# Splitting the first half of the block-diagonal q load between SyncE's queue and ScalarE's queue

## The chip, the cores and the metric

The kernel runs on one core of one Trainium2 chip. The metric is the device time of one execution in microseconds (us): a median over runs. The engines are TensorE (PE, with its weight loads as PEld), VectorE (DVE), ScalarE (ACT), GpSimd (POOL) and SyncE (SP). SyncE computes nothing here: it waits on semaphores and issues DMAs. ScalarE computes and also issues DMAs, from its own queue.

## The reference, cut to what matters

One decoder layer on 16 sequences of 256 tokens, 512 features. The change touches the first attention, in which every token attends over its own heads: 16 query groups against 32 key halves, not over other tokens.

```python
def _L0_attn_ref(x, Wq, Wk, Wv, Wo, bo, lq1, lq2, lk1, lk2):
    q = _split_qk(x @ Wq.T, b, n) * SCALE
    k = _split_qk(x @ Wk.T, b, n)
    v = (x @ Wv.T).reshape(b, n, H, 2 * D).transpose(0, 2, 1, 3)
    att = softmax(nan_to_num(einsum('bnqd,bnkd->bnqk', q, k)))
    diff = att[:, :, :H, :H] - lam * att[:, :, H:, H:]
    out = einsum('bnah,bhnd->bnad', diff, v)
    out = out * rsqrt(mean(out * out, axis=-1) + EPS) * (1.0 - LAM_INIT)
    return out.reshape(b, n, DIM) @ Wo.T + bo

x = _layernorm(x + _L0_attn_ref(x, ...))
x = _layernorm(x + _L0_xattn_ref(x, ctx, ctx, decay))   # a decayed scan over the sequence
x = _layernorm(x + _L0_ffn_ref(x, W_fc, W_proj))        # ternary weights, squared relu, rms norm
```

## The kernel before, in words

The 4096 tokens are cut into 8 blocks of 512 (`NSB`, index `i`). Phase A (`phase_a`, lines 312 to 323) runs bodies 0 to 7, one per block, in the first 475 us or so; bodies 2 to 5 sit in a hardware loop and compute their addresses and semaphore values in registers, bodies 0, 1, 6 and 7 are written out. Phase B runs the rest of the layer over the same blocks. Each engine has its program; they meet in semaphores alone, and each engine and each DMA queue takes its work in the order in which it is written.

Body `i` of phase A holds three blocks at once: the projections of block `i`, the scores and softmax of block `i-1`, and the product with v of block `i-2`.

- **Projections.** TensorE makes twelve chunks `n` = 0 to 11 of block `i` (`project`, line 533; 0 to 3 are q, 4 to 7 k, 8 to 11 v). ScalarE copies each chunk out of PSUM (`f_copy`, line 813: lines 820 and 822) and at once issues its DMA to a DRAM scratch (lines 827 and 829: `q_scr`, `k_scr`, `v_scr`). `f_sb` has three buffers, so `f_copy(n)` first waits until chunk `n-3` has landed. A chunk is 256 KB; a chunk of v is written in 1024 runs of 256 bytes.
- **Loads for the scores.** SyncE reads k back as `k2` (1 MB, line 372) and q as `qbd`, a block-diagonal layout of eight lanes (line 367, eight DMAs of 64 KB, each 256 runs of 256 bytes). A half `s` of q is loaded at a time: the first half by `first_half_load(i)` (line 382) late in body `i`, the second by `second_half_load(i)` in body `i+1`.
- **Scores.** TensorE makes four quarters `c` of the scores of block `i-1` (`scores`, line 550, matmuls of line 562), behind projection chunks 0, 1, 6 and 8. Quarter 0 waits for the first half of q and for k2, quarter 2 for the second half.
- **Softmax.** VectorE takes a quarter from PSUM (`soft_first`, line 1013), ScalarE makes its exponentials (`exps`, line 834), VectorE sums and scales (`soft_second`, line 1041 first). After the last quarter VectorE turns the result into `dt` (line 1067), and SyncE lays it out as `dbd` (line 397).
- **Ternary weights.** Each body also makes one slice of both ffn weights: SyncE loads `w_in` (lines 416 and 412), ScalarE takes `w_abs` and `w_sign` (lines 847 and 851), GpSimd multiplies, SyncE writes the slice back (line 420). The second slice's `w_sign(i, 1)` follows `f_copy(10)` on ScalarE.

SyncE's order in a body is: load of x for the next block (line 406), `dbd`, write and load of `w_in`, second half of q, v, write and load of `w_in`, first half of q (`k2_load`, then eight `q_load` DMAs), and then in body 0 the two 1 MB writes of `wo_hi` and `wo_lo` (line 349), in bodies 2 to 7 the 1 MB write of `o_sb` (line 402). ScalarE's order late in a body is: `f_copy(8)`, `exps(i-1, 2)`, `f_copy(9)`, `w_abs(i, 1)`, `f_copy(10)`, `w_sign(i, 1)`, `f_copy(11)`, `exps(i-1, 3)`, and then `f_copy(0)` of the next body.

Of the kernel before, what the change touches and what calls it, by code (L numbers as in the profile page):

```python
# [36 lines left out]
H = 16  # L37
HD = D // H
QD = HD // 2
LANES = P // H  # L40
G = SB // LANES
# [18 lines left out]
def at(i, per, k):  # L60

    return i * per + k


def lane_slot(t):

    return (t % 4) * 2 + t // 4


def later(i):  # L70

    return not (isinstance(i, int) and i == 0)


def program(nc, x_in, xt_in, ctx_in, w_qkvo, bo, lq1, lq2, lk1, lk2, decay, fc_in, proj_in, out):
    x_t = x_in.rearrange("b s d -> (b s) d").rearrange("(i t p) d -> i p t d", i=NSB, p=P)
    out_t = out.rearrange("b s d -> (b s) d").rearrange("(i t p) d -> i p t d", i=NSB, p=P)
    q_scr = nc.dram_tensor("q_scr", [NSB, D, SB], F32, kind="Internal").ap()
# [7 lines left out]
    with ExitStack() as stack:  # L86
        def sem(name):
            return stack.enter_context(nc.semaphore(name))
# [11 lines left out]
        def sb(r, name, shape, dt):  # L100
            size = int(np.prod(shape[1:])) * (2 if dt == BF16 else 4)
            where = spot[r]
            spot[r] += (size + 31) // 32 * 32
            return nc.alloc_sbuf_tensor_at(name, shape, dt, offset=where)
# [40 lines left out]
        qbd = sb("y", "qbd", [P, LANES, H, G], F32)  # L145
# [54 lines left out]
        zeroed = sem("zeroed")  # L200
# [6 lines left out]
        f_wr = [sem(f"f_wr{n}") for n in range(3)]  # L207
        qbd_ld = sem("qbd_ld")
        k2_ld, v2_ld, dbd_ld = sem("k2_ld"), sem("v2_ld"), sem("dbd_ld")
        d_tr, o_wr = sem("d_tr"), sem("o_wr")  # L210
        s_ps = sem("s_ps")
# [132 lines left out]
        def _(sp):  # L344
# [6 lines left out]
            def hold(*waits):  # L351


                for n, (signal, value) in enumerate(waits):
                    if n and not isinstance(value, int):
                        sp.sem_inc(passed, 1)
                    sp.wait_ge(signal, value)
                if not isinstance(waits[-1][1], int):
                    sp.sem_inc(passed, 1)

            def f_written(i, chunks):

                return [(f_wr[n % 3], at(i, 64, 16 * (n // 3 + 1))) for n in chunks]

            def q_load(i, s):
                for t in range(LANES):
                    sp.dma_start(qbd[H * t:H * (t + 1), lane_slot(t), :, :],  # L367
                                 q_scr[i, s * 256:(s + 1) * 256, t * G:(t + 1) * G]
                                 .rearrange("(d a) g -> d a g", a=H)).then_inc(qbd_ld, 16)

            def k2_load(i):
                sp.dma_start(k2[:], k_scr[i].rearrange("t (d h) g -> (t d) h g", h=2 * H)).then_inc(k2_ld, 16)
# [9 lines left out]
            def first_half_load(i):  # L382

                hold(*([(s_ps, at(i, 16, 0))] if later(i) else [(zeroed, 2)]),
                     *f_written(i, (0, 1, 5, 6, 7)))
                k2_load(i)
                q_load(i, 0)

            def second_half_load(i):
                hold((s_ps, at(i, 16, 8)), *f_written(i, (2, 3)))  # L390
                q_load(i, 1)
# [48 lines left out]
            def body(i, par, do_2, do_1):  # L440
                if later(i) and not (isinstance(i, int) and i == NSB - 1):
                    x_load(i + 1, 1 - par)
                if do_2:
                    dbd_load(i - 2)
                if later(i):
                    w_write(i - 1, 1)
                    w_load(i, 0)
                if do_1:
                    second_half_load(i - 1)
                if do_1:  # L450
                    v2_load(i - 1)
                w_write(i, 0)
                w_load(i, 1)
                first_half_load(i)
                if not later(i):
                    wo_write()
                if do_2:
                    o_write(i - 2)
# [332 lines left out]
        def _(act):  # L791
            def w_upper(m, k):
                if m == 0:
                    act.wait_ge((*wq_part, wraw_ld[0])[k], 16)
                elif k == 0:
                    act.wait_ge(wraw_ld[m], 16)
                nc.scalar.activation(weight_part(m, k, wh, 0), weight_raw(m)[:, k, :], ACT.Copy,
                                     scale=QSCALE if m == 0 else 1.0).then_inc(wtr_hi, 1)

            def x_upper(i, par, k):  # L800
                if not later(i):
                    act.wait_ge((*x_part, xa_ld)[k], 16)
                elif k == 0:
                    act.wait_ge(xa_ld, at(i, 16, 16))
                nc.scalar.activation(xth[:, par, k, :], x_raw[:, par, k, :], ACT.Copy).then_inc(xt_hi, 1)  # L805
# [7 lines left out]
            def f_copy(i, n):  # L813
                act.wait_ge(f_ps, at(i, 12, n + 1))
                if n >= 3 or later(i):

                    act.wait_ge(f_wr[n % 3], at(i, 64, 16 * (n // 3)))
                rows = slice((n % 4) * P, (n % 4 + 1) * P)
                if n < 8:
                    nc.scalar.activation(f_sb[:, n % 3, :], ps_f[:, n % 2, :], ACT.Copy).then_inc(f_ev, 1)  # L820
                else:
                    nc.scalar.activation(f_sb[:, n % 3, :].rearrange("p (l m g) -> p l m g", l=LANES, m=4),
                                         ps_f[:, n % 2, :].rearrange("p (m l g) -> p l m g", l=LANES, m=4),
                                         ACT.Copy).then_inc(f_ev, 1)
                act.wait_ge(f_ev, at(i, 12, n + 1))
                if n < 4:
                    act.dma_start(q_scr[i, rows, :], f_sb[:, n % 3, :]).then_inc(f_wr[n % 3], 16)
                else:
                    act.dma_start((k_scr, v_scr)[n // 8][i, :, rows, :].rearrange("t f g -> f t g"),
                                  f_sb[:, n % 3, :].rearrange("p (t g) -> p t g", g=G)).then_inc(f_wr[n % 3], 16)  # L830

            def exps(i, c):
                act.wait_ge(s_sub, at(i, 4, c + 1))
                nc.scalar.activation(sc[:, c % 2, :, :], sc[:, c % 2, :, :], ACT.Exp).then_inc(s_exp, 1)

            def mixed(i, c):
                act.wait_ge(av_cp, at(i, 4, c + 1))
                if c >= 1:
                    act.wait_ge(o_red, at(i, 4, c))
                nc.scalar.activation(o_sq[:].rearrange("p (j g e) -> p j g e", j=4, e=HD),  # L840
                                     o_chunk(c).rearrange("p e j g -> p j g e"), ACT.Square).then_inc(av_sq, 1)

            def w_abs(i, u):
                act.wait_ge(wt_ld, at(i, 32, 16 * (u + 1)))
                if u or later(i):
                    act.wait_ge(wt_qs, at(i, 4, 2 * u))
                nc.scalar.activation(w_b[:], w_in[:], ACT.Abs).then_inc(wt_b, 1)

            def w_sign(i, u):
                act.wait_ge(wt_b, at(i, 2, u + 1))  # L850
                nc.scalar.activation(w_in[:], w_in[:], ACT.Sign).then_inc(wt_sg, 1)

            def body(i, par, do_2, do_1):
                for n in range(12):
                    f_copy(i, n)
                    if not later(i) and n < 8:
                        w_upper(2 + n // 4, n % 4)
                    if do_1 and n in (1, 3, 8, 11):
                        exps(i - 1, (1, 3, 8, 11).index(n))
                    if n == 2:  # L860
                        w_abs(i, 0)
                        w_sign(i, 0)
                    if do_2 and n in (4, 5, 6):
                        mixed(i - 2, n - 4)
                    if do_2 and n == 6:
                        mixed(i - 2, 3)
                    if n == 7 and not (isinstance(i, int) and i == NSB - 1):
                        for k in range(KC):
                            x_upper(i + 1, 1 - par, k)
                    if n == 9:  # L870
                        w_abs(i, 1)
                    if n == 10:
                        w_sign(i, 1)
                if not later(i):
                    act.wait_ge(lam_step, 2)
                    nc.scalar.activation(lexp[:], lsum[:], ACT.Exp).then_inc(lam_exp, 1)

            phase_a(act, body)


# [38 lines left out]
            def hidden_square(i, j):  # L919
# [5 lines left out]
                nc.scalar.activation(h_sq[:, j % 2, :], h_sb[:, j % 4, :], ACT.Square).then_inc(hq_done, 1)  # L925

            exps(NSB - 1, 0)
            exps(NSB - 1, 1)
            mixed(NSB - 2, 0)
            mixed(NSB - 2, 1)  # L930
# [545 lines left out]
```

## Time and profile before

| | |
|---|---|
| median of 3 runs | 1148.79 us (1144.92 to 1149.48) |
| the profiled execution, its own time | 1146.96 us |
| its span, first to last instruction | 1145.1 us |
| PE busy | 1042.4 us (91%) |
| DVE busy | 932.2 us (81%) |
| ACT busy | 566.3 us (49%) |
| SyncE's DMA queue q1 | 113.57 MB |
| ScalarE's DMA queue q10 | 25.17 MB |
| q loads `qbd<-q_scr` | 128 DMAs of 64 KB, median 4.2 us from issue to landing |

The page gives busy time per engine, the DMA queues, and the chain of work that ended last, followed back from the last instruction. Times in the rows below are microseconds from the start of the span; a row's first number is its start and its second its length, unless the group says otherwise. A bracket at the end of a row is the engine's idle time ahead of it and what ended it.

### The profile page before, as it was taken

The numbers are of one execution on the slowest core, as the hardware profiler recorded it, in microseconds if no ns is written. First come the engines' busy times: TensorE is split into PE (matmuls) and PEld (weight loads), VectorE is DVE, ScalarE is ACT, GpSimd is POOL, SyncE is SP. The second block draws the span as 40 slices with busy tenths as digits, with TensorE's granted clock in tenths as the row PEclk, the third lists the DMA queues.
The fourth block names the chain that finished last, engine by engine and source line by source line (L and its number), as shares of the span: only waits on it lengthen the run. The fifth ranks groups of instructions, "written<-read, shape, count | busy, mean of one in ns | idle before, by whom it ended". The sixth has DMA issues, their size and how long they took to land.

```text
span 1145.1 us, 20366 instructions
## 1 busy us (share of the span) xinstructions
PE 1042.4 (91%) x7008; PEld 823.3 (72%) x7008; DVE 932.2 (81%) x1668; ACT 566.3 (49%) x866; POOL 242.7 (21%) x237
## 2 busy tenths in 40 slices
PE   6999999999999997545898999999999999999994
PEld 5777666667667775434687888888888888888883
DVE  4579898888989999997677896987979969798555
ACT  5342424243333342411656566566665766656672
POOL 5312433425252525052122002020020100200000
PEclk9999999999999998666999999999999999999998
DMA  7887686959696867897041410413014112110010
GB/s 280 273 202 185 137 247 128 254 124 247 138 239 148 207 149 201 228 235 261 1 110 38 111 38 0 110 37 73 37 37 110 37 55 55 37 38 1 1 37 37
DMA packets 166535, 139.71 MB, mean 122 GB/s; under 512 B 139968, under 2 KB 139968, under 8 KB 160576
## 3 DMA queue, kind: packets, MB, share of 16 engines
q1 hardware_dynamic: 95296, 113.57, 36.1%
q10 hardware_dynamic: 71168, 25.17, 8.8%
q8 instruction: 47, 0.77, 0.3%
q14 instruction: 24, 0.20, 0.1%
HBM read 82.09 MB, written 52.43 MB: 117 GB/s over the span
## 4 chain that ended last, share of the span: by engine, by line
PE 56%; DVE 16%; SPq 8%; ACT 6%; DMA 6%; issue 5%; ACTq 1%; POOL 1%; DVEq 0%; POOLq 0%
PE ps_f L699 19%; PE ps_s L715 17%; PE ps_o L651 6%; PE ps_f L545 6%; PE ps_s L562 3%; SPq L397 3%; SPq L465 3%; DMA w_scr<-w_in 2%; DVE row_sum L1041 2%; DMA w_in<-in_fc_turned 2%; DVE st L1054 1%; DVE xtl L991 1%; DVE o_sb L1076 1%; SPq L367 1%; ACT xth L805 1%
## 5 line engine op out<-in xcount | busy, mean ns | idle before, releaser
L699 PE MATMUL ps_f<-x2h,w 128*128 128x512 f32 x512 | 204.3, 399 | 1.8 <-DVE x2l L1224 1.6
L699 PE MATMUL ps_f<-x2l,w 128*128 128x512 f32 x512 | 200.7, 392 | 0.0
L715 PE MATMUL ps_s<-w,hh 128*128 128x512 f32 x500 | 196.8, 394 | 2.0 <-DVE o_sb L1076 2.0
L715 PE MATMUL ps_s<-w,hl 128*128 128x512 f32 x500 | 195.0, 390 | 0.0
L1232 DVE TENSOR_TENSOR hl<-h_sb,hh 128x512 fp32r<-128x512 f32 x128 | 96.1, 751 | 101.1 <-ACT hh L917 101.0
L545 PE MATMUL ps_f<-xth,wh 128*128 128x512 f32 x376 | 155.4, 413 | 3.9 <-issue 2.1
L545 PE MATMUL ps_f<-xtl,wh 128*128 128x512 f32 x376 | 146.8, 391 | 0.0
L545 PE MATMUL ps_f<-xth,wl 128*128 128x512 f32 x376 | 146.8, 391 | 0.0
L1421 POOL TENSOR_TENSOR xb<-xb,bob 128x512 f32<-128x512 f32 x32 | 49.2, 1569 | 441.8 <-DMA xb<-in_x 441.8
L562 PE MATMUL ps_s<-qbd,k 128*32 128x128 f32 x2048 | 124.8, 411 | 9.3 <-DMA qbd<-q_scr 9.3
L907 ACT ACTIVATE r_sb<-ps_f 128x512 f32<-128x512 f32 x128 | 75.4, 589 | 87.2 <-PE ps_f L699 87.1
L562 PEld LDWEIGHTS ps_s<-qbd,k 128*32 128x32 f32 x2048 | 82.9, 147 | 46.0 <-issue 9.5
L925 ACT ACTIVATE h_sq<-h_sb 128x512 f32<-128x512 f32 x128 | 79.3, 620 | 71.8 <-DVE h_acc L1243 71.8
L699 PEld LDWEIGHTS ps_f<-x2h,w 128*128 128x128 f32 x512 | 96.9, 189 | 22.5 <-issue 1.9
L699 PEld LDWEIGHTS ps_f<-x2l,w 128*128 128x128 f32 x512 | 96.8, 189 | 19.3
L715 PEld LDWEIGHTS ps_s<-w,hh 128*128 128x128 f32 x500 | 93.9, 188 | 21.4 <-issue 2.4
L715 PEld LDWEIGHTS ps_s<-w,hl 128*128 128x128 f32 x500 | 93.9, 188 | 19.0
L1402 POOL TENSOR_TENSOR w_in<-w_in,gscale 128x512 f32<-128x512 f32 x32 | 52.9, 1652 | 221.9 <-DVE gscale L1103 207.9
L545 PEld LDWEIGHTS ps_f<-xth,wh 128*128 128x128 f32 x376 | 70.8, 188 | 31.1 <-issue 15.0
L820 ACT ACTIVATE f_sb<-ps_f 128x512 f32<-128x512 f32 x64 | 38.3, 599 | 102.5 <-PE ps_f L545 92.7
L913 ACT ACTIVATE h_sb<-r_sb 128x512 f32<-128x512 f32 x128 | 80.9, 632 | 6.4 <-ACT r_sb L907 2.8
L1243 DVE TENSOR_TENSOR h_acc<-h_acc,h_sq 128x512 f32<-128x512 f32 x112 | 83.3, 743 | 0.1
(143 smaller groups left out, 1832.1 us busy)
## 6 DMA issues: line engine op xcount, KB each, us to landing
q_scr<-f_sb ACTq DMA_DIRECT2D x32, 256.0 KB, 4.0
k_scr<-f_sb ACTq DMA_DIRECT2D x32, 256.0 KB, 2.8
w_scr<-w_in SPq DMA_DIRECT2D x16, 512.0 KB, 5.6
k<-k_scr SPq DMA_DIRECT2D x8, 1024.0 KB, 8.2
qbd<-q_scr SPq DMA_DIRECT2D x128, 64.0 KB, 4.2
v_scr<-f_sb ACTq DMA_DIRECT2D x32, 256.0 KB, 5.6
v<-v_scr SPq DMA_DIRECT2D x64, 128.0 KB, 5.5
o_scr<-o_sb SPq DMA_DIRECT2D x8, 1024.0 KB, 5.6
```

The lines of the kernel that those rows point to most:

```text
L545: last = nc.tensor.matmul(ps_f[:, n % 2, :], w[:, n // 4, k, cols], xx[:, par, k, :], start=(k == 0 and xx is xth and w is wh), stop=(k == ...
L562: last = nc.tensor.matmul(ps_s[32 * j:32 * (j + 1), 2 * (c % 2) + gq // 4, (gq % 4) * P:(gq % 4 + 1) * P], k2[:, :, g], qbd[:, :, :, g].re ...
L651: last = nc.tensor.matmul(proj_bank(i, t), a[:, k, rows], w[:, k, :], start=(k == 0 and w is woh and a is oth), stop=(k == KC - 1 and a is ...
L699: last = nc.tensor.matmul(ps_f[:, j % 2, :], w1[:, j // 2, k, (j % 2) * P:(j % 2 + 1) * P], xx[:, k, :], start=(k == 0 and xx is x2h), sto ...
L715: last = nc.tensor.matmul(ps_s[:, t, :], a[:, j % 4, t * P:(t + 1) * P], w2[:, j, :], start=(j == 0 and a is hh), stop=(j == HC - 1 and a ...
L907: nc.scalar.activation(r_sb[:], ps_f[:, j % 2, :], ACT.Relu).then_inc(r_done, 1)
L913: nc.scalar.activation(h_sb[:, j % 4, :], r_sb[:], ACT.Square).then_inc(h_done, 1)
L925: nc.scalar.activation(h_sq[:, j % 2, :], h_sb[:, j % 4, :], ACT.Square).then_inc(hq_done, 1)
L1232: nc.vector.tensor_tensor(hl[:, j % 4, :], h_sb[:, j % 4, :], hh[:, j % 4, :].bitcast(F32), ALU.subtract).then_inc(hl_done, 1)
L1243: nc.vector.tensor_tensor(h_acc[:], h_sq[:, 0, :] if j == 1 else h_acc[:], h_sq[:, j % 2, :], ALU.add).then_inc(ha_done, 1)
L1402: nc.gpsimd.tensor_tensor(w_in[:, half(r)], w_in[:, half(r)], gscale[:, half(r)], ALU.mult).then_inc(wt_md, 1)
L1421: nc.gpsimd.tensor_tensor(xb[:, t, :], xb[:, t, :], bob[:], ALU.add).then_inc(xb_bias, 1)
```

## The change

The first half of q is no longer loaded by eight DMAs behind k2 on SyncE's queue. The four even lanes stay on SyncE and go in front of k2. The four odd lanes are issued by ScalarE behind `w_sign(i, 1)`, in front of `f_copy(11)`, with the waits that SyncE had made for them: the last scores of the block before (in body 0 the zeroed buffer) and the landed chunks of q. The second half of q stays as it was. The semaphore `qbd_ld` still counts all eight lanes.

```diff
-            def q_load(i, s):
-                for t in range(LANES):
+            def q_load(i, s, lanes=range(LANES)):
+                for t in lanes:
                     sp.dma_start(qbd[H * t:H * (t + 1), lane_slot(t), :, :],
...
                      *f_written(i, (0, 1, 5, 6, 7)))
+                q_load(i, 0, range(0, LANES, 2))
                 k2_load(i)
-                q_load(i, 0)
...
+            def q_odd_lanes(i):
+                act.wait_ge(s_ps, at(i, 16, 0)) if later(i) else act.wait_ge(zeroed, 2)
+                for n in range(2):
+                    act.wait_ge(f_wr[n], at(i, 64, 48))
+                for t in range(1, LANES, 2):
+                    act.dma_start(qbd[H * t:H * (t + 1), lane_slot(t), :, :],
+                                  q_scr[i, 0:256, t * G:(t + 1) * G]
+                                  .rearrange("(d a) g -> d a g", a=H)).then_inc(qbd_ld, 16)
...
                     if n == 10:
                         w_sign(i, 1)
+                        q_odd_lanes(i)
```

## Rows read from the trace of the kernel before

**Rows 1.** The page, busy us of each engine, share and instructions
```profile
PE 1042.4 (91%) x7008; PEld 823.3 (72%) x7008; DVE 932.2 (81%) x1668; ACT 566.3 (49%) x866; POOL 242.7 (21%) x237
```

**Rows 2.** Chain that ended last, 15 to 130 us: start, length, what
```profile
44.65 4.60 DMA qbd<-q_scr
49.30 3.92 PE ps_s L562 x64
...
78.25 2.96 PE ps_f L545 x12
```

**Rows 3.** The same chain in 200 to 235 us, from body 3 to 4
```profile
216.78 1.14 DVE row_sum L1041
...
227.54 4.54 DMA w_scr<-w_in
```

**Rows 4.** The same chain at the end of phase A
```profile
444.31 0.61 ACT f_sb L822
445.37 1.07 ACT sc L834
```

**Rows 5.** Timeline of PE, quarter 0 of the scores, four of eight
```profile
49.30 3.92 PE L562 MATMUL ps_s<-qbd,k 128*32 128x128 f32 x64 [0.89 <-DMA qbd<-q_scr]
...
158.53 3.92 PE L562 MATMUL ps_s<-qbd,k 128*32 128x128 f32 x64 [1.92 <-DMA qbd<-q_scr]
...
217.62 3.92 PE L562 MATMUL ps_s<-qbd,k 128*32 128x128 f32 x64
...
446.74 7.61 PE L562 MATMUL ps_s<-qbd,k 128*32 128x128 f32 x128 [2.46 <-DMA qbd<-q_scr]
```

**Rows 6.** Timeline of SyncE's queue, end of body 0
```profile
38.01 7.25 SPq L367 DMA_DIRECT2D qbd<-q_scr  x8
...
46.43 1.26 SPq L406 DMA_DIRECT2D x_raw<-in_x_turned  x1
```

**Rows 7.** Timeline of ScalarE and its queue, from body 0 to body 1
```profile
43.16 2.38 ACTq L829 DMA_DIRECT2D v_scr<-f_sb  x1
45.89 1.06 ACT L851 ACTIVATE w_in<-w_in 128x1024 f32<-128x1024 f32 x1 [2.77 <-issue]
...
48.92 0.63 ACT L820 ACTIVATE f_sb<-ps_f 128x512 f32<-128x512 f32 x1 [0.43 <-DMA v_scr<-f_sb]
...
57.81 0.62 ACT L820 ACTIVATE f_sb<-ps_f 128x512 f32<-128x512 f32 x1 [8.27 <-DMA v_scr<-f_sb]
```

**Rows 8.** Line 367, second half in body 4: issue ns, starts; landing
```profile
L367 SPq DMA_DIRECT2D qbd<-q_scr x8: 563/564/664, 233.3 to 238.7; - x8
...
DMA to landing us min/median/max: 2.6/2.9/3.7
```

**Rows 9.** The same line behind the loop, 456 to 461 us
```profile
L367 SPq DMA_DIRECT2D qbd<-q_scr x8: 589/608/617, 456.0 to 460.6; - x8
```

**Rows 10.** Line 829, landing of v chunk 11 issued at 47.86 and 154.55
```profile
DMA to landing us min/median/max: 12.0/12.0/12.0
...
DMA to landing us min/median/max: 4.9/4.9/4.9
```

**Rows 11.** Timeline of ScalarE late in body 3: w_sign, f_copy(11), exps
```profile
210.52 1.06 ACT L851 ACTIVATE w_in<-w_in 128x1024 f32<-128x1024 f32 x1 [0.54 <-ACT f_sb L822]
212.58 0.60 ACT L822 ACTIVATE f_sb<-ps_f 128x512 f32<-128x512 f32 x1 [1.00 <-PE ps_f L545]
...
215.49 1.06 ACT L834 ACTIVATE sc<-sc 128x1024 f32<-128x1024 f32 x1 [2.31 <-DVE sc L1031]
```

**Rows 12.** Timeline of DVE, body 3 to 4: row sum, then scores taken
```profile
216.70 1.21 DVE L1041 TENSOR_REDUCE row_sum<-sc 128x32 f32<-128x1024 f32 x1
...
223.06 1.24 DVE L1018 STREAM_TRANSPOSE st<-ps_s 128x1024 f32<-128x1024 f32 x1
```

**Rows 13.** DMA issues of the page: count, KB each, median us to landing
```profile
k<-k_scr SPq DMA_DIRECT2D x8, 1024.0 KB, 8.2
```

**Rows 14.** Waits, who waited for whom: us in total, times, longest
```profile
PE ps_s L562 <- DMA qbd<-q_scr: 9.3, 6, 2.5
```

## The prediction

> **What bounds the kernel now.** I read the page first: PE is busy for 91% of the span and no other engine comes near it [rows 1]. That is a mean over two phases, so I went on to the chain that ended last, and read it where the changed loads lie, between the bodies of phase A. It shows three different limits.
>
> From body 0 to body 1 the chain runs through the load itself: the last q lane is on its way from 44.65 for 4.60 us, then quarter 0 of the scores starts at 49.30, and from there PE stays on the chain without a break up to 81 us [rows 2]. PE had 0.89 us of idle time there, ended by the q load [rows 5]. Any delay of quarter 0 here is a delay of everything.
>
> In the bodies behind it the chain leaves the load. It goes from the softmax of the last quarter (row sum at 216.78) by the turned result and SyncE's queue to the weight write at 227.54 [rows 3], and from there through ScalarE and PE back to the softmax. PE does wait for q in several of these bodies, up to 1.92 us [rows 5], but quarter 0 is off the chain: it ends at 221.5 (217.62 + 3.92) and DVE takes it only at 223.06 [rows 5, 12]. That is 1.5 us of cover per body.
>
> At the end of phase A ScalarE is on the chain with the two instructions in front of which the odd lanes are put: f_copy(11) at 444.31, then the exponentials at 445.37 [rows 4].
>
> **The change part by part.**
>
> *SyncE's queue.* It keeps four of eight q issues, now in front of k2. That frees some 3.6 us of its issuing in body 0 (half of 7.25 [rows 6]) and k2, issued just ahead of the lanes at 37.6, goes out that much later, at about 41.2. It takes 8.2 us to land [rows 13], so it is there at 49.4, as late as the old lanes: 0, and 0.2 late at worst. Behind the loads SyncE waits in bodies 2 to 7 for GpSimd's result (`o_write`), so I take 0 there. In body 0 the two 1 MB writes of wo follow with no such wait and go out up to 3.6 us earlier. This matters below.
>
> *When the odd lanes are issued.* One q issue costs 0.77 us in the loop (starts from 233.3 to 238.7, seven steps [rows 8]) and 0.65 us outside (456.0 to 460.6 [rows 9]): four cost 3.1 or 2.6 us. For the three waits I add 0.3 and 0.2 us, an estimate from these steps (a step in the loop is 0.2 us longer than its issue of 0.56). The trace has no DMA issue directly behind a compute instruction, so I can't see whether the queue goes on while w_sign runs: from w_sign's start or from its end is a difference of 1.06 us [rows 11]. I take the start and keep the end for the range. In body 3 the last odd issue ends at 210.52 + 0.1 + 3.4 = 214.0.
>
> *From body 0 to body 1.* ScalarE's queue is held in the issue of v chunk 10 until 45.54, and w_sign starts at 45.89 [rows 7]. The odd issues then end at 45.89 + 0.1 + 2.8 = 48.8; if the hold vanishes because SyncE has fewer lanes in flight, at about 46.9. Earliest landing is 2.6 us later, the fastest q lane in any row [rows 8]: 49.5. So a gain is excluded, since before, the last lane landed at 49.25. But the odd lanes stand behind v chunk 10 in ScalarE's queue, and what that queue does there is in the trace. Chunk 9 had landed when f_copy(0) started at 48.92, and chunk 10 only when f_copy(1) could start at 57.81, an idle time of 8.27 us ended by this DMA [rows 7]. So 256 KB took 8.9 us, while SyncE's three 1 MB transfers (wo twice, x), issued behind the lanes and the last of them at 46.43, were moving [rows 6]. Chunk 11, issued at 47.86, took 12.0 us and landed at 59.9 [rows 10]. The odd lanes have the same number of 256-byte runs as such a chunk (4 x 256 against 1024) and take chunk 11's place: behind chunk 10, beside the same three transfers, which now start earlier. In the old order the lanes stood in front of these transfers. So the bounds are 49.5 and 59.9, and the nearest row by far is chunk 11's. I take 3 us off it, because chunk 11 is no longer among what has to move first and the DMA queues get SyncE's writes sooner: 57. Quarter 0 then starts 7.7 us late (bounds +0.3 and +10.7), on the chain, with no cover.
>
> The Trainium skill bears on this place (DMA: Bandwidth & Descriptors). Its section "Issuing engines are not separate DMA queues" speaks against the change: DMAs from different engines run on the same 16 DMA engines and interleave, so a second issuing engine saves only issue time. By that alone the sum would be that of the first rival below. Its section "Queues, rings and completion order" says that a DMA engine takes turns between the queues packet by packet; by that rule a queue of small packets beside one of large ones falls behind, and the sum is the forecast's. The trace agrees with the second, 256 KB in 8.9 us beside 3 MB.
>
> *Bodies 1 to 6, ScalarE.* f_copy(11) moves from 212.58 to 214.1, ends at 214.7, its DMA issue at 215.1. The exponentials started at 215.49 because DVE wasn't ready earlier, and DVE used them at 216.70 [rows 11, 12]: no delay. With the other start (+1.06) they start at 216.2 and end at 217.2, 0.5 us late; a held issue as in body 0 would make it 1 us. f_copy(11) itself is covered: PE needs its bank only behind quarter 0. I take 0.3 us for each of six bodies, 1.8 us (bounds 0 and 6).
>
> *Bodies 1 to 6, PE.* By chunk 11's landing the lanes of body 2 would be there at 154.55 + 4.9 = 159.45 [rows 10], where quarter 0 started at 158.53 [rows 5]: 0.9 us late. The 1.5 us of cover takes that: 0. If the 1 MB write of o_sb slows ScalarE's queue and the lanes come 2.5 us late, 1 us per body remains: 5 us as upper end over the five bodies from 2 on. The PE waits for q that might vanish give nothing, since they are off the chain.
>
> *The end of phase A.* w_sign there starts as far ahead of f_copy(11) as in body 3 (2.1 us [rows 11]), and the issues cost 2.8 us outside the loop: f_copy(11) and the exponentials come 0.7 to 1.8 us late, all of it on the chain [rows 4]. I take 1.1.
>
> *Sum.* 7.7 + 1.8 + 1.1 = 10.6 us on the profiled execution's 1146.96 (span 1145.1 and 1.9 around it): 1157.6. That execution lies 1.8 us under the median of the runs, so I give 1158.
>
> **The rivals.**
>
> *The odd lanes don't fall behind.* If a queue's small reads pass beside large writes, the lanes land 2.6 to 4.6 us after an issue that ends at 46.9 to 48.8, thus at 49.5 to 53.4: +2.2 us in the middle. With 1.8 us for the other places the time is about 1151, not slower by what can be told. For it: v_scr is written to DRAM and q is read from it, so chunk 11 need not be a measure. Against it: chunk 10 is still ahead in the same queue. It decides if the odd lanes land before 53.
>
> *ScalarE's queue becomes the bound of the softmax.* If issues start only behind w_sign, or are held because chunks 9 and 10 are still in flight, the exponentials are 1 us late in six bodies and 2.3 at the end: 7.7 + 6 + 2.3 = 16, 1163. For it: the 2.38 us issue of chunk 10 [rows 7]. Against it: elsewhere v issues take 0.4 us.
>
> *The waits go and the time with them.* PE's waits before quarter 0 for q sum to 9.3 us [rows 14]; all gone would give 1138. Against it: only 0.89 of them is on the chain, and 49.5 is already later than 49.25.
>
> That the change doesn't do what it says, bring lanes sooner, is no case of its own: in body 3 the last lane is issued at 214.0 instead of 212.1, and that is part of the forecast.
>
> **How the numbers follow.** A run of this kernel can be told from no change at about 0.5%, 5.7 us. Forecast (1153 to 1161): 0.54. No falling behind (1147 to 1153): 0.23. ScalarE's queue (1161 to 1170): 0.20. Faster: 0.03. The forecast's low end under 1154.5 adds 0.03 to no change: slower 0.71, same 0.26, faster 0.03. The range from 1149 to 1169 takes in the low bound (0.3 + 0 + 0.7, near 1149 by the median) and the high one (10.7 + 6 + 1.8, with part of the 5).
>
> **What would show it.** Right: PE's idle time before quarter 0 near 49 us grows to 6 to 9 us, ended by the q load, and everything in body 1 shifts by it; chunk 11 lands after the lanes; the exponentials near 445 start about 1 us later behind f_copy(11); the distance from quarter 0 to quarter 0 in bodies 2 to 6 stays within 0.5 us. Wrong: that first wait stays under 4 us, or the bodies in the loop grow by over 1 us each.

## The result, and the profile after

The changed kernel takes 1166.38 us (median; 1163.63 to 1169.19) against 1148.02 us for the kernel before on the same chip: 18.4 us more, a ratio of 1.0149 with a 95% interval from 1.0121 to 1.0178. It is slower. (The ratios in this text are not the quotients of the medians, here 1.0160, and differ from them by about 0.1% at most.) The execution whose profile follows took 1168.66 us, with a span of 1166.9; the one of before took 1146.96.

The first view is the page, busy time of each engine. Every engine has about the work it had (PE 3.8 us more than the 1042.4 of [rows 1], with as many matmuls), and the span is 21.8 us longer, so most of the lost time is idle time.

```profile
PE 1046.2 (90%) x7008; PEld 826.5 (71%) x7008; DVE 930.2 (80%) x1668; ACT 566.7 (49%) x866; POOL 241.1 (21%) x237
```

The second is the list of waits, which names it: PE before quarter 0 of the scores, waiting for q. In [rows 14] that was 9.3 us in total with 2.5 as the longest.

```profile
PE ps_s L562 <- DMA qbd<-q_scr: 31.7, 7, 10.8
```

The third is ScalarE's timeline from body 0 to body 1, with the instructions of [rows 7]. Line 860 is `w_sign`, line 837 the new odd lanes.

```profile
41.84 0.42 ACTq L829 DMA_DIRECT2D v_scr<-f_sb  x1
...
44.56 0.38 ACTq L829 DMA_DIRECT2D v_scr<-f_sb  x1
44.98 1.06 ACT L860 ACTIVATE w_in<-w_in 128x1024 f32<-128x1024 f32 x1 [0.46 <-ACT f_sb L822]
45.09 12.16 ACTq L837 DMA_DIRECT2D qbd<-q_scr  x4
57.36 0.60 ACT L822 ACTIVATE f_sb<-ps_f 128x512 f32<-128x512 f32 x1 [11.31 <-DMA v_scr<-f_sb]
```

Four issues that should take 2.6 us took 12.16. The last bracket has to be read with care: it puts ScalarE's 11.31 us of idle time down to a landed v chunk. The buffer that f_copy(11) needs was that of chunk 8, and that had landed at 44.15 (issued at 40.05, 4.1 us to landing). ScalarE could not start because it was itself still busy issuing: the chain of the same stretch shows which issue it was.

```profile
44.98 0.06 ACT w_in L860
...
45.09 9.58 ACTq L837
...
54.70 0.82 ACTq L837
...
56.23 4.38 DMA qbd<-q_scr
...
60.65 3.91 PE ps_s L562 x64
```

The first odd lane was held 9.58 us in its issue; the other three took 0.82, 0.64 and 1.02. Quarter 0 starts at 60.65, against 49.30 in [rows 5]. The same chain at the end of phase A, to be read beside [rows 4]:

```profile
459.04 1.69 ACTq L837
...
461.43 1.45 ACTq L837
...
462.90 5.04 DMA qbd<-q_scr
...
467.99 7.73 PE ps_s L562 x128
...
475.73 0.59 SPq L367
```

And PE's idle time before the next and the last of the eight quarters 0 (timeline of PE in 2 us around each, so the length is that of the part shown). In the kernel before, the next had no idle time and the last 2.46 us [rows 5]. In the five between, it is 1.65, none, 2.12, 1.71 and 3.47 us (before 1.92, none, 1.11, 1.69 and 1.25).

```profile
115.76 1.63 PE L562 MATMUL ps_s<-qbd,k 128*32 128x128 f32 x24 [4.98 <-DMA qbd<-q_scr]
...
467.99 1.39 PE L562 MATMUL ps_s<-qbd,k 128*32 128x128 f32 x20 [6.94 <-DMA qbd<-q_scr]
```

Measured by the starts of the quarters 0, the first comes 11.4 us later than before (1.4 of it were there already when v chunk 8 was issued, 40.05 against 38.65), the step to the second is 5.1 us longer, the step behind that 2.9 shorter, the four steps from 172.15 to 409.20 are 3.8 longer together, and the last is 3.8 longer: 21.2 of the 21.8 us. The large losses are thus at 60.65, at 115.76 and at 467.99. They belong to the loads of bodies 0, 1 and 7, all written out in front of or behind the hardware loop.

### The profile page after: what moved, and what is told of

The parts are those of the page before. It is cut to its first block, busy times and chain, and to the rows that moved or that the text cites. A ratio compares the mean times of both kernels' runs of the same rounds, so it can differ in the third digit from the quotient of the medians.

```text
span 1166.9 us, 20378 instructions
## 1 busy us (share of the span) xinstructions
PE 1046.2 (90%) x7008; PEld 826.5 (71%) x7008; DVE 930.2 (80%) x1668; ACT 566.7 (49%) x866; POOL 241.1 (21%) x237
## 4 chain that ended last, share of the span: by engine, by line
PE 65%; DVE 10%; DMA 6%; SPq 6%; ACT 5%; issue 4%; ACTq 3%; POOL 1%; DVEq 0%; POOLq 0%
PE ps_f L699 18%; PE ps_s L715 17%; PE ps_f L545 12%; PE ps_s L562 7%; PE ps_o L651 6%; SPq L465 3%; DMA qbd<-q_scr 2%; ACTq L837 2%; SPq L397 2%; DMA w_scr<-w_in 2%; DVE row_sum L1051 1%; DMA w_in<-in_fc_turned 1%; PE ps_o L583 1%; DVE o_sb L1086 1%; DMA w_raw<-in_qkvo 1%
## 5 line engine op out<-in xcount | busy, mean ns | idle before, releaser
L699 PEld LDWEIGHTS ps_f<-x2h,w 128*128 128x128 f32 x512 | 97.0, 189 | 22.6 <-issue 1.9
L545 PEld LDWEIGHTS ps_f<-xth,wh 128*128 128x128 f32 x376 | 71.9, 191 | 32.7 <-issue 15.6
```

What stands on the lines that cost most here:

```text
L545: last = nc.tensor.matmul(ps_f[:, n % 2, :], w[:, n // 4, k, cols], xx[:, par, k, :], start=(k == 0 and xx is xth and w is wh), stop=(k == ...
L699: last = nc.tensor.matmul(ps_f[:, j % 2, :], w1[:, j // 2, k, (j % 2) * P:(j % 2 + 1) * P], xx[:, k, :], start=(k == 0 and xx is x2h), sto ...
```

## The experiments

### The four places, one at a time

The edit keeps the new order in some bodies and the old one in the others. For body 0:

```diff
+def split(i):
+    return isinstance(i, int) and i == 0
...
-                q_load(i, 0, range(0, LANES, 2))
-                k2_load(i)
+                if split(i):
+                    q_load(i, 0, range(0, LANES, 2))
+                    k2_load(i)
+                else:
+                    k2_load(i)
+                    q_load(i, 0)
...
                         w_sign(i, 1)
-                        q_odd_lanes(i)
+                        if split(i):
+                            q_odd_lanes(i)
```

> The change in body 0 alone; bodies 1 to 7 load q as before. Theory (queue): the odd lanes stand in ScalarE's queue behind v chunks 9 and 10, which move slowly beside SyncE's wo writes; PE waits some 10 to 11 us before the first quarter 0 and nothing gives it back: before + 9 to 11 us, about 1157 to 1160. Rival (softmax): the cost is ScalarE's issuing in front of the exponentials, evenly over bodies 1 to 7; body 0 has no exponentials, so before + 0 to 2 us.

Measured: 1159.13 against 1148.43 us, ratio 1.0103 [1.0064, 1.0142], 10.7 us more. PE's wait before quarter 0 is 11.29 us. ScalarE's queue in that run (timeline; line 838 is v, line 846 the odd lanes):

```profile
40.07 0.43 ACTq L838 DMA_DIRECT2D v_scr<-f_sb  x1
...
42.79 0.38 ACTq L838 DMA_DIRECT2D v_scr<-f_sb  x1
43.54 1.06 ACT L869 ACTIVATE w_in<-w_in 128x1024 f32<-128x1024 f32 x1 [0.78 <-ACT f_sb L831]
43.64 11.09 ACTq L846 DMA_DIRECT2D qbd<-q_scr  x4
54.84 0.60 ACT L831 ACTIVATE f_sb<-ps_f 128x512 f32<-128x512 f32 x1 [10.24 <-DMA v_scr<-f_sb]
```

It is the picture of the whole change. The largest part of the loss sits here.

For body 1 the predicate is `i == 1`, for bodies 2 to 6 `not isinstance(i, int) or i == NSB - 2`, for body 7 `i == NSB - 1`.

> The change in body 1 alone. Queue: the x load of 1 MB issued at the end of body 1 runs beside the odd lanes; they land 5 us late, the 1.5 us of cover takes part of it: before + 2 to 5 us. Softmax: the exponentials of one body come 0 to 1 us late: before + 0 to 1 us.

Measured: 1153.59 us, ratio 1.0041 [1.0019, 1.0063], 5.2 us more. The chain of that run goes through the odd lanes:

```profile
94.56 1.73 ACTq L846
...
97.64 6.39 DMA qbd<-q_scr
...
104.26 3.92 PE ps_s L571 x64
```

The last lane left at 97.64 and took 6.39 us. The 1 MB load of x had been issued on SyncE's queue just before:

```profile
97.28 0.35 SPq L415 DMA_DIRECT2D x_raw<-in_x_turned  x1
```

In body 1 there is no `o_write` whose wait keeps SyncE back, so the load of x is SyncE's next transfer. It did not move, the lanes did. SyncE's timeline in the kernel before:

```profile
88.28 5.21 SPq L367 DMA_DIRECT2D qbd<-q_scr  x8
96.92 0.35 SPq L406 DMA_DIRECT2D x_raw<-in_x_turned  x1
```

There the last lane was issued at 92.8; on ScalarE's queue the last one went out 4.8 us later, because it stands behind `w_sign`, and then it ran beside x. PE waited 4.97 us for q, where the kernel before had no wait. Part of this was regained: from this quarter 0 to the next it is 56.32 us (104.26 to 160.58) against 59.24 before.

> The change in bodies 2 to 6 alone. Queue: quarter 0 comes at most 1 us later per body and DVE takes it later still: before + 0 to 4 us in all. Softmax: 1 us for each of five bodies: before + 5 us or more.

Measured: 1151.86 us, ratio 1.0021 [0.9994, 1.0048]. The interval contains 1. Five bodies together cost between nothing and 5.5 us. In body 2 of that run the last odd lane was held 1.36 us in its issue (156.58), took 6.8 us to land beside the 1 MB write of `o_sb` issued at 157.49, and PE waited 5.52 us; for the lanes of the other four bodies the wait was 2.24 us at most.

> The change in body 7 alone. Queue: the lanes land 3 to 4 us late beside the 1 MB write of o_sb, the scores of the last block end late, and SyncE's second half of q, which waits for them, holds up everything behind it: before + 3 to 5 us. Softmax: the last exponentials come 1 to 2 us late: before + 1 to 2 us.

Measured: 1151.72 us, ratio 1.0028 [1.0005, 1.0051], 3.3 us more. The chain of that run, from f_copy(10) to the issue of `dbd` (line 406):

```profile
440.96 0.61 ACT f_sb L831
...
442.11 1.59 ACTq L846
...
444.38 1.41 ACTq L846
...
446.61 0.61 ACT f_sb L831
...
447.67 1.06 ACT sc L852
...
453.26 0.54 SPq L406
```

From f_copy(10) to the exponentials it is 6.71 us; in the kernel before it was 4.25 (441.12 to 445.37 [rows 4]). Two of the four issues were held, 1.59 and 1.41 us. But this path won by 0.4 us only: the scores ended at 457.98 (quarter 0 at 450.37, and 7.61), and the second half of q, which waits for them too, was issued at 458.37. In the whole change the scores are what ended last (467.99 and 475.73 in the chain above).

The four medians add up to 10.7 + 5.2 + 3.4 + 3.3 = 22.6 us, 4.2 more than the whole change. The intervals are together wider than that, so nothing can be read from it.

### Is it what SyncE's queue moves at the same time?

SyncE waits behind k2 until all eight lanes have landed, in every body, before it goes on:

```diff
                 q_load(i, 0, range(0, LANES, 2))
                 k2_load(i)
+                hold((qbd_ld, at(i, 256, 128)))
```

> The changed kernel, with one wait more in every body: SyncE, behind k2, waits until all eight lanes have landed, so that no 1 MB transfer of its queue (wo, o_sb, x) runs beside the odd lanes. Beside-transfers theory: the first wait of PE for q falls from 10.8 to 2 to 4 us, the second from 5.0 to under 2.5, and the time to before + 4 to 8 us, 1152 to 1157. Rival (ScalarE's queue is slow by its own v chunks, whatever runs beside): the first wait stays over 8 us and the time at 1162 or more.

Measured: 1154.18 against 1149.22 us, ratio 1.0040 [1.0020, 1.0061]: the loss falls from 18.4 to 5.0 us. PE's first two waits for q are 1.51 and 2.29 us. From the first quarter 0 to the second it is 52.80 us (47.71 to 100.51), against 55.03 in the run of body 1 and 49.99 before. So 2.2 of the 5.0 us of body 1 come from what SyncE moves beside the lanes, and 2.8 are left without it, with the lanes issued later than before. Then the same wait in body 0 alone, once with the change in body 0 alone and once with the whole change:

> The change in body 0 alone, and SyncE waits there behind k2 until all eight lanes of q have landed before it issues the two 1 MB writes of wo. Theory (the 10.7 us of body 0 come from SyncE's large transfers, which hold up the v chunks and with them the odd lanes): chunk 10 lands about 5 us after its issue, no issue on ScalarE's queue is held for long, quarter 0 starts near 48, and the time is 0 to 2 us over the kernel before. Rival (four more DMAs on ScalarE's queue are enough, whatever runs beside them): the first odd issue is held for 5 us or more again, quarter 0 starts near 58, and the time is 8 to 11 us over.

Measured: 1148.35 against 1148.77 us, ratio 1.0004 [0.9982, 1.0026]. The 10.7 us of body 0 are gone. The same stretch of ScalarE's timeline (line 839 is v, line 847 the odd lanes) and PE's quarter 0:

```profile
40.27 0.44 ACTq L839 DMA_DIRECT2D v_scr<-f_sb  x1
...
42.99 0.38 ACTq L839 DMA_DIRECT2D v_scr<-f_sb  x1
43.74 1.06 ACT L870 ACTIVATE w_in<-w_in 128x1024 f32<-128x1024 f32 x1 [0.78 <-ACT f_sb L832]
43.84 2.75 ACTq L847 DMA_DIRECT2D qbd<-q_scr  x4
46.70 0.60 ACT L832 ACTIVATE f_sb<-ps_f 128x512 f32<-128x512 f32 x1 [1.90 <-DMA v_scr<-f_sb]
```

```profile
49.53 1.85 PE L572 MATMUL ps_s<-qbd,k 128*32 128x128 f32 x28 [1.29 <-DMA qbd<-q_scr]
```

ScalarE issues the same DMAs in the same order as in the run of body 0 alone, up to the first odd lane within 0.2 us of the times there. What has moved is on the other queue: the two writes of wo, and with them the load of x (45.36 to 50.38) and the weight write (49.77 to 51.46) behind them. The hold began at 43.64, before x was issued, so of these only wo can have started it; the runs don't tell how much x added. The table has issue and landing of each (the start of its issue, plus the time to landing that the view of its line gives):

| DMA | before | whole change | body 0 alone | body 0 alone, SyncE waits |
|---|---|---|---|---|
| wo_hi (1 MB, SyncE) | 45.37 to 52.57 | 42.59 to 51.19 | 40.81 to 49.51 | 49.51 to 53.51 |
| v chunk 9 (256 KB, ScalarE) | 40.44 to 48.84 | 41.84 to 57.64 | 40.07 to 55.67 | 40.27 to 46.37 |
| v chunk 10 (256 KB, ScalarE) | 43.16 to 57.76 | 44.56 to 58.66 | 42.79 to 57.09 | 42.99 to 47.59 |
| first odd lane, held in its issue | | 9.58 us | 8.72 us | 0.71 us |
| last lane of q | 49.25 | 60.63 | 59.27 | 49.46 |

Chunk 9 takes 15.6 us with wo beside it and 6.1 us without. k2, 1 MB as well, was issued at 40.10 and 40.28 and ran beside it in both.

> The whole change, with that wait of SyncE in body 0 alone. If the body-0 part is what the runs of the single parts say, the time is 18.4 - 10.7 = 7.7 us over the kernel before (range 6 to 10), so that body 1 keeps a wait of some 5 us before quarter 0 and the end of phase A its late exponentials. If instead the wait in the later bodies is what gave the earlier run with a wait in every body its gain, the time stays over 12 us.

Measured: 1156.28 against 1148.77 us, ratio 1.0074 [1.0050, 1.0099], 7.5 us more, where 7.7 were expected. Body 1 keeps its wait (5.19 us) and so does the last quarter 0 (6.75 us).

### Other places for the odd lanes

In body 0, the odd lanes in front of v chunk 8 instead of behind chunk 10:

```diff
+                    if n == 7 and not later(i):
+                        q_odd_lanes(i)
...
                         w_sign(i, 1)
-                        q_odd_lanes(i)
+                        if later(i):
+                            q_odd_lanes(i)
```

> The changed kernel, with the odd lanes of body 0 issued behind f_copy(7), in front of v chunk 8, instead of behind chunk 10; other bodies as changed. Queue theory (what stands ahead of the lanes decides): the lanes land by about 45, the first wait of PE is under 1 us and the time 10 us under the changed kernel, about 1156. Rival (a read from ScalarE's queue is slow beside wo wherever it stands): the first wait stays over 6 us and the time within 4 us of the changed kernel's 1166.

Measured: 1159.99 against 1149.22 us, ratio 1.0084 [1.0067, 1.0101]. Quarter 0 starts at 49.09 without a wait, yet 10.8 us are lost to the kernel before, against 18.4: 4 us more than the 1156 of the theory, and 3.3 more than in the run before, in which body 0 cost nothing. Other bodies than 0 are as in the whole change. What was held up is now the v chunks. ScalarE's queue in its timeline:

```profile
39.99 0.41 ACTq L829 DMA_DIRECT2D v_scr<-f_sb  x1
...
43.71 8.44 ACTq L829 DMA_DIRECT2D v_scr<-f_sb  x1
52.20 1.08 ACT L860 ACTIVATE w_in<-w_in 128x1024 f32<-128x1024 f32 x1 [8.51 <-issue]
```

Chunks 8 and 9 took 15.1 us each, chunk 10 was held 8.44 us in its issue, f_copy(11) came at 55.22, and with it quarter 1, at 61.29 instead of 56.09: PE waited 2.87 us for it, and then its twelve projection matmuls took 0.63 us each instead of 0.39, at a granted clock of 0.50. So it takes no odd lane for ScalarE's queue to be held: with the lanes out ahead of wo (39.71), the v chunks are held by themselves. Whether a read beside wo, with nothing ahead of it in the queue, would be slow too is not shown; of the four lanes, issued from 36.31 to 38.6, three landed in 3.4 to 3.8 us and the last in 9.5.

All eight lanes on SyncE, the even ones in front of k2 and the odd ones behind it, nothing on ScalarE:

```diff
                 q_load(i, 0, range(0, LANES, 2))
                 k2_load(i)
+                q_load(i, 0, range(1, LANES, 2))
...
                         w_sign(i, 1)
-                        q_odd_lanes(i)
```

> The order alone: all eight lanes on SyncE's queue, the even ones in front of k2, the odd ones behind it; ScalarE issues none. Queue theory: before + 0 to 1 us, PE's waits for q as before within 1 us each, since all of it stands in front of the 1 MB transfers. Rival (k2 issued later is what is late): PE waits for k2, and the time is before + 5 us or more.

Measured: 1151.38 us, ratio 1.0031 [1.0007, 1.0055]. The order by itself costs between nearly nothing and 0.5%; PE's waits for q are 8.9 us in total, as before.

In body 7 alone, the odd lanes behind the exponentials:

```diff
                         exps(i - 1, (1, 3, 8, 11).index(n))
+                    if n == 11 and split(i):
+                        q_odd_lanes(i)
...
                         w_sign(i, 1)
-                        if split(i):
-                            q_odd_lanes(i)
```

> The change in body 7 alone, but with the odd lanes issued behind the exponentials of the last quarter instead of in front of f_copy(11). In the run with the change in body 7 alone, f_copy(11) and these exponentials came 2.3 to 2.5 us later, behind the held issues, and quarter 0 began 3.6 us later; its time was 3.3 us over the kernel before. Theory (the cost is the late exponentials, since the chain goes from them by the turned result to SyncE's issues): the exponentials start 1.1 us behind f_copy(11) again as before, dbd is issued as early as before against quarter 0's neighbours, and the time is 0 to 1 us over the kernel before, though quarter 0 starts later still, 5 us or more late. Rival (the cost is the late quarter 0): 4 to 6 us over.

Measured: 1154.24 against 1149.67 us, ratio 1.0048 [1.0030, 1.0066], 4.6 us more. The theory fell. The exponentials are back at 1.05 us behind f_copy(11), and still this is no better than the place in front of it; the time is the rival's. The chain says why:

```profile
450.89 3.79 DMA qbd<-q_scr
...
454.72 7.73 PE ps_s L571 x118
462.46 0.59 SPq L372
```

SyncE may load the second half of q only when quarters 0 and 1 have been made (`second_half_load` waits for them), and everything that starts phase B stands behind that load on SyncE's queue. In the kernel before, these quarters ended at 454.35 (446.74 + 7.61 [rows 5]) and SyncE was busy with `dbd` until 455.9. So two paths lead to the same queue, 1.6 us apart: from the exponentials by `dbd`, and from quarter 0 by the second half. From f_copy(10) to the first issue of the second half it is 14.92 us before (441.12 to 456.04), 17.41 with the lanes in front of f_copy(11) (440.96 to 458.37, by the first path), and 18.91 with the lanes behind the exponentials (443.55 to 462.46, by the second).

### The stretch that bounds the loop

The chain before went from the softmax by eight `dbd` issues on SyncE to the weight write [rows 3]. To test that reading, the kernel before with these issues split in two around the write:

```diff
-                    dbd_load(i - 2)
+                    dbd_load(i - 2, range(0, 4))
                 if later(i):
                     w_write(i - 1, 1)
+                if do_2:
+                    dbd_load(i - 2, range(4, LANES))
+                if later(i):
                     w_load(i, 0)
```

> The kernel before, with one other edit on the chain: of the eight dbd issues four go in front of the weight write and four behind it, inside the time in which SyncE waits for that write to land. If the chain from the softmax through SyncE to the weights is what bounds bodies 2 to 6, each of the bodies from 2 on gets up to 2.5 us shorter: before - 4 to - 14 us. If it only looks so, because PE and VectorE are as late by themselves: before within 2 us.

Measured: 1142.35 against 1149.22 us, ratio 0.9936 [0.9917, 0.9955]. That is faster than both kernels. SyncE's timeline in the kernel before, whose write goes out at 227.54 [rows 3], and then in this run (line 397 is `dbd`, line 420 the weight write):

```profile
221.94 5.24 SPq L397 DMA_DIRECT2D dbd<-dt  x8
```

```profile
217.76 3.30 SPq L397 DMA_DIRECT2D dbd<-dt  x4
221.52 0.37 SPq L420 DMA_DIRECT2D w_scr<-w_in  x1
221.94 2.48 SPq L397 DMA_DIRECT2D dbd<-dt  x4
```

From the first issue of `dbd` to the write it is 3.76 us instead of 5.60. The expectation that follows reads more out of it, a write 6 us earlier and 1.7 us per body. But the 6 us compare points of two executions in which this body doesn't start at the same time; and from the second quarter 0 to the last, over six bodies, the trace has 343.3 us against 347.5 (98.69 to 442.02, and 99.29 to 446.74), 0.7 us per body. Going further, with all eight behind it (`w_write(i - 1, 1)`, then `dbd_load(i - 2)`, then `w_load(i, 0)`):

> The kernel before, with all eight dbd loads put behind the weight write on SyncE's queue (and in front of the weight load). In the run with the loads split in two, the bodies of the loop became shorter by about 1.7 us each, since the write started 6 us earlier. If the write is what the chain hangs on, this gives the same or up to 4 us more: 1138 to 1143. If SyncE then waits for GpSimd's result ahead of dbd, the product with v becomes late, and the time is that of the kernel before or above.

Measured: 1155.76 against 1148.77 us, ratio 1.0060 [1.0040, 1.0080]. The 1138 to 1143 were missed: it is slower, as the other branch has it.

```profile
226.90 0.36 SPq L420 DMA_DIRECT2D w_scr<-w_in  x1
227.37 5.24 SPq L397 DMA_DIRECT2D dbd<-dt  x8
```

That is SyncE's timeline in this run. GpSimd's second product of the slice ends at 226.67 (line 1407, 225.47 for 1.20 us), and the write goes out behind it at 226.90. VectorE had finished `dt` at 223.04 (line 1068, 221.79 for 1.25 us), so `dbd` could have gone then and is 4.3 us late behind the wait. That the product with v became late by it is argued, not shown. In the kernel before the same product ends at 225.47 (224.25 and 1.22) and the write goes out 2.1 us behind it. In the run of the split the same product ends at 221.28 (220.11 and 1.17) and the write goes out at 221.52: just as soon as its data is there, with four issues of `dbd` made while it was not.

## Why the prediction was right, and where its terms were off

The direction and the place held: 1158 was forecast with a range from 1149 to 1169, and 1166.4 came. The mechanism of the largest term held in its cause, ScalarE's queue slowed by SyncE's large transfers, though not in its form; most sizes were too small. The time is also not in the forecast's own band (1153 to 1161, 0.54) but in that of the rival "ScalarE's queue becomes the bound of the softmax" (1161 to 1170, 0.20). Part of that rival came true: an issue held with chunks 9 and 10 in flight, but in body 0, where no softmax waits, and the exponentials 2.6 us late at the end of phase A, where it had 2.3. Its 6 us in the bodies between did not come. (With all of the 1.8 us between the profiled execution and the median, instead of 0.4, the forecast would have been 1159.4.)

**From body 0 to body 1: 7.7 forecast, 10.7 measured (body 0 alone).** The bounds were 0.3 and 10.7, the upper one from chunk 11's landing at 59.9 [rows 10]. The step that failed is the 3 us taken off it, because "the DMA queues get SyncE's writes sooner". An earlier start of wo doesn't clear the way: it catches one chunk more. Before, chunk 9 had landed by 48.92 [rows 7]; with wo out 2.8 us earlier it lands at 57.64, and the odd lanes stand behind two stuck chunks. The bound itself, without the 3 us, is what was measured, but that is in part luck. The bound has all four lanes issued by 48.8 and slow on their way, like chunk 11 (12.0 us). That step, "the odd issues then end at 48.8", failed too: the first lane was held 9.58 us in its issue, and the last was issued at 56.23 and landed in 4.4 us. The hint was in [rows 7], where chunk 10's issue took 2.38 us; it was given to the rival alone.

The run in which SyncE waits shows the cause, not only the place: with wo and what stands behind it on SyncE's queue held back, the same issues by ScalarE cost nothing. "The odd lanes don't fall behind" (1151) is refuted: the lanes land at 60.63, not before 53. With that wait they land at 49.46, but the whole change still takes 1156, for body 1 and the end of phase A.

The Trainium skill (DMA: Bandwidth & Descriptors) has two rules that were weighed here. Its section "Issuing engines are not separate DMA queues" says that issuing from several engines saves only issue time; here not even that was saved: in body 0 SyncE's issuing fell from 7.25 us [rows 6] to 2.80, and ScalarE's four issues took 12.16. Its section "Queues, rings and completion order" says that each DMA engine takes turns between queues packet by packet; chunk 9 with 6.1 us without wo and 15.6 us beside it agrees with that, though no run here shows the turns themselves.

**Body 1: 0.3 forecast, 5.2 measured.** This is the step that failed most. "The 1.5 us of cover takes that" was worked out for lanes 0.9 us late, from rows of bodies 2 and 3, and it was applied to body 1. In body 3 the last lane was to be issued 1.9 us later than before (214.0 against 212.1); in body 1 it was 4.8 us later. Moving the lanes also took away what had protected them in the old order: they stood in front of x in the same queue, and now the last one takes 6.39 us beside it. PE waits 4.97 us. With SyncE waiting for the lanes in every body, this wait was 2.29 us; with the wait in body 0 alone it was 5.19. The cover itself was there, and more of it: before, VectorE took this quarter 0 at 105.75, 2.5 us after its end (99.29 + 3.92). It was too small for 5 us.

**Bodies 2 to 6: 1.5 forecast for ScalarE and 0 for PE, 3.4 measured, with an interval that contains 0.** The 2.5 us by which `o_write` might delay the lanes were kept as an upper end, and body 2 of the single run shows that it can happen. For ScalarE, in the loop of the whole change the four issues take 3.19 us and the exponentials wait for DVE, not for them:

```profile
226.18 3.19 ACTq L837 DMA_DIRECT2D qbd<-q_scr  x4
229.53 0.60 ACT L822 ACTIVATE f_sb<-ps_f 128x512 f32<-128x512 f32 x1 [2.53 <-DMA v_scr<-f_sb]
...
231.22 1.06 ACT L843 ACTIVATE sc<-sc 128x1024 f32<-128x1024 f32 x1 [1.10 <-DVE sc L1041]
```

That is the cover that the prediction named, and in this body of the loop it speaks against the rival "ScalarE's queue becomes the bound of the softmax". The choice that issuing starts with w_sign's start held: in the written-out bodies 0.1 us behind it (44.98 and 45.09), in the loop 0.24 (225.94 and 226.18).

**End of phase A: 1.1 forecast, 3.3 measured.** The issues were sized at 2.8 us in total with 1.1 of them late; two were held and the exponentials came 2.5 us later. The second path, from quarter 0 by the second half of q, was missing from the sum altogether, and in the whole change it is the one that ended last.

**SyncE's order: 0 forecast, between 0.07% and 0.55% measured.** Where it goes was not found.

**The signs that were named.** The first wait was to grow to 6 to 9 us and grew to 10.84. Chunk 11 lands after the lanes (62.88 against 60.63), as forecast. The exponentials at the end of phase A start 6.87 us after f_copy(10) (457.88 to 464.75) instead of 4.25, 2.6 us later rather than 1. The distance from quarter 0 to quarter 0 was to stay within 0.5 us in bodies 2 to 6; the five distances from 115.76 to 409.20 changed by -2.9, +3.9, -1.8, -0.1 and +1.9 us. Their sum is +1.0, far from the 1 us each that was to speak against the forecast. This sign was badly chosen: the second of these distances (59.1 us before) is also 63.7 and 62.7 us in the runs of body 1 and body 7 alone, whose loop is that of the kernel before. It varies by 4 us from run to run, so a single one says nothing about the change.

## What to carry to other kernels

Before a load is moved to a second queue, look at what is queued behind it on the first: in one queue it stands in front of the next large transfer, in two it runs beside it, and the work of the old queue can start earlier. Look as well at when the new engine gets to the issue: in body 1 this alone was more than half of the delay. Cost the moved DMA by the slowest DMA of its kind that ran beside that transfer, not by the fastest, and don't discount it without a row. ScalarE computed nothing while its issue was held, so a load belongs on the queue of a compute engine only where nothing urgent follows on that engine.

## What was not expected of the hardware

The issue of a DMA can be held for as long as a whole transfer: 9.58 us for one of 64 KB whose neighbours took 0.64 to 1.02, with two 256 KB writes in 256-byte runs unfinished ahead of it in the queue. The engine that issues is stopped with it (ScalarE idle for 11.31 us). With the same two writes ahead of it but no wo beside them, it took 0.71. SyncE's own issues were not held in that time: x at 47.12 took 0.33 us and the weight write at 51.23 took 0.34. What holds the issue the profile doesn't say.

TensorE's granted clock falls in such waits. In the changed kernel PE was idle from 49.8 to 60.65; the clock was 1.00 up to 54 us, 0.62 from 54 to 56 and 0.50 from 56 to 64. Quarter 0 took 3.91 us all the same (3.92 before), and to quarter 1 it was 6.87 us instead of 6.79, so there it cost next to nothing. Where projection matmuls come first, it costs more. The view of stretches in the run with the change in body 1 alone, around an idle time of 4.17 us that isn't a wait for q and lies in the unchanged loop (columns: stretch, busy us of PE, PEld, DVE, ACT and POOL with instructions, then the granted clock, the DMA share, GB/s):

```profile
216.00:218.00 2.00, 0.00 (x0) 0.00 (x0) 2.00 (x2) 0.35 (x1) 0.54 (x1) 0.83 1.14 285
...
220.00:222.00 2.00, 2.00 (x6) 1.53 (x5) 1.90 (x4) 0.00 (x0) 1.16 (x1) 0.50 0.93 360
222.00:224.00 2.00, 2.00 (x6) 1.32 (x4) 1.80 (x3) 0.00 (x0) 0.00 (x0) 0.50 0.59 234
```

At 0.50, 1.2 of 2.4 GHz, PE made 6 projection matmuls in 2 us; in the same stretch of the run at 1.00, between 212 and 214 us, it made 10. At the same place of the kernel before PE was idle for 2.13 us and the clock stayed at 1.00. From the end of that idle time to quarter 0 it was 2.94 us there (214.68 to 217.62) and 5.37 in this run (218.87 to 224.24): 2.0 us of longer idling and 2.4 of slower matmuls make up 4.5 of the 4.6 us by which this body was longer. What ended the idle time the profile doesn't say.
